# Attention scores from two float32r parts in the array's halves instead of three bfloat16 parts

**Profile.** The page is one execution under the profiler, slowest core; times in us unless marked ns, Lnnn a source line. Parts: engine busy times, 40 slices in busy tenths (PEclk is TensorE's granted clock), DMA queues, the critical chain, the costliest instruction groups (busy, mean ns, idle before and its releaser), DMA issues. The chain is left out here.

```text
span 843.8 us, 16826 instructions
## 1 busy us (share of the span) xinstructions
PE 702.2 (83%) x5102; PEld 389.9 (46%) x5102; DVE 523.7 (62%) x1296; ACT 458.3 (54%) x915; POOL 323.2 (38%) x436
## 2 busy tenths in 40 slices
PE   3399799879999969799999999999730999999900
PEld 1133344334544424354444544442320899999900
DVE  5298588657899858589987799881260122222246
ACT  4406466646667746466676666677500555555505
POOL 6011145112224543212555422156243255555556
PEclk9558899989999989899999999999955899999955
DMA  2524602540530452212054143001133987777464
GB/s 80 67 35 61 106 1 42 67 65 12 85 91 2 71 103 43 54 53 91 2 95 92 39 70 90 3 13 33 34 89 104 310 261 227 220 230 224 137 171 128
DMA packets 68674, 78.05 MB, mean 93 GB/s; under 512 B 9181, under 2 KB 50655, under 8 KB 68592
## 3 DMA queue, kind: packets, MB, share of 16 engines
q1 hardware_dynamic: 59824, 66.46, 34.5%
q0 software_dynamic: 4544, 8.47, 3.2%
q10 hardware_dynamic: 4224, 2.10, 1.0%
HBM read 43.88 MB, written 14.76 MB: 70 GB/s over the span
## 5 line engine op out<-in xcount | busy, mean ns | idle before, releaser
L629 ACT ACTIVATE pt<-ring_exp 128x512 f32<-128x512 f32 (+1 forms) x608 | 318.4, 577 | 223.9 <-PE ring_exp L1004 219.3
L713 DVE TENSOR_REDUCE neg<-ring_max 128x1 f32<-128x512 f32 (+3 forms) x608 | 365.9, 655 | 91.3 <-PE ring_max L991 46.7
L987 PE MATMUL ring_max<-k_st,q_st 96*128 96x512 bf16 (+3 forms) x768 | 247.0, 346 | 22.2 <-DMA k_st<-parts 14.4
L1004 PE MATMUL ring_exp<-q_st,k_st 99*128 99x512 bf16 (+3 forms) x768 | 226.8, 333 | 22.9 <-DMA q_st<-shift_t 19.1
L1020 PE MATMUL o_bank<-pt,v_aug 128*32 128x512 f32 (+3 forms) x1536 | 165.1, 503 | 1.4 <-POOL pt L519 0.8
L519 POOL TENSOR_SCALAR_AFFINE_SELECT pt<-pt 128x512 f32<-128x512 f32 x128 | 81.3, 636 | 213.3 <-ACT pt L629 211.5
L1004 PEld LDWEIGHTS ring_exp<-q_st,k_st 99*128 99x128 bf16 x768 | 70.4, 99 | 159.8 <-ACT pt L629 97.1
L987 PEld LDWEIGHTS ring_max<-k_st,q_st 96*128 96x128 bf16 x768 | 77.4, 101 | 74.0 <-DVE neg L713 37.1
L1258 POOL DMA_INDIRECT y_dram<-y_gated,dest_i x78 | 76.7, 983 | 80.7 <-DVE y_gated L1340 68.8
L991 PE MATMUL ring_max<-causal,ident_b 128*128 128x128 bf16 x512 | 104.4, 229 | 0.0
L1335 DVE TENSOR_TENSOR y_sum<-yp,w 128x256 f32<-128x256 f32 x39 | 16.6, 425 | 113.4 <-PE yp L1408 113.4
(11 more groups left out here) (132 smaller groups left out, 493.3 us busy)
## 6 DMA issues: line engine op xcount, KB each, us to landing
w<-in_w_all SPq DMA_DIRECT2D x39, 578.0 KB, 4.5
q_st<-parts SPq DMA_DIRECT2D x144, 64.0 KB
k_st<-parts SPq DMA_DIRECT2D x144, 64.0 KB
xin<-rows_dram SPq DMA_DIRECT2D x39, 130.0 KB, 2.8
rows<-x_dram SPq DMA_DIRECT2D x16, 256.0 KB, 3.0
x_t<-in_xT SPq DMA_DIRECT2D x4, 512.0 KB, 5.5
x_res<-in_x SPq DMA_DIRECT2D x4, 512.0 KB, 3.8
x_dram<-x SPq DMA_DIRECT2D x8, 256.0 KB, 2.3
```

What stands on the lines that cost most here:

```text
L629: act.activation(pt[:, slot, k * per_bank:(k + 1) * per_bank, 0:w], ring_exp[(FILL0[g] + k) % RING_EXP][:, 0:per_bank * w].rearrange("p (h ...
L713: dve.tensor_reduce(neg[:, q % 2, piece, h0:h0 + heads, i], ring_max[n % RING_MAX][:, 0:heads * w].rearrange("p (h w) -> p h w", w=w), AX. ...
L987: last = pe.matmul(out, q_st[q][0:SHIFT_ROW, h0 + h, P * i:P * (i + 1)], k_st[q][0:SHIFT_ROW, h0 + h, k0:k0 + w], start=True, stop=not diag)
L1004: last = pe.matmul(ring_exp[s % RING_EXP][:, h * w:(h + 1) * w], k_st[q][0:SHIFT_ROW + PARTS, k * per_bank + h, P * j:P * (j + 1)], q_st[q ...
```

**Timings so far.**

| | us |
|---|---|
| median of 3 runs (lowest to highest) | 847.84 (846.18 to 855.66) |
| the profiled execution, first to last instruction | 843.8 |
| TensorE busy | 702.2 (83%) |
| TensorE weight loads busy | 389.9 (46%) |
| VectorE busy | 523.7 (62%) |
| ScalarE busy | 458.3 (54%) |
| GpSimd busy | 323.2 (38%) |

**Reference program.**

```python
def attention(x, W_attn, b_attn, W_proj, b_proj):      # x: (4, 1024, 128), 16 heads of 8
    q, k, v = heads(split(x @ W_attn.T + b_attn))
    q, k = q * f, k * f                                # f: a factor by position and channel
    att = einsum('bhqd,bhkd->bhqk', q, k) / sqrt(8)
    att = softmax(where(causal, att, lowest))
    return merge(einsum('bhqk,bhkd->bhqd', att, v)) @ W_proj.T + b_proj

x = layernorm(x + attention(x, ...))
x = layernorm(x + moe(x, ...))   # top 2 of 8 experts, 128 -> 512 -> relu -> 128, gates by softmax
```

**Modification.**

`q` and `k` are each split into two parts: `high`, rounded to float32r by ScalarE, and what is left of them, by GpSimd. All four products of parts stand in 32 rows, and a row of zeros (for the maxima) or the rows of the shift follow. Heads 0 and 2 stand in partitions 0 to 63, heads 1 and 3 in partitions 64 to 127, and the order of banks is changed so that neighbouring banks use different halves. The mask of the maxima is added in two matmuls of 64 rows instead of one of 128. The fixed rows are written by DMAs at the start, and the three-part split of the maxima and the clears of `q_st` and `k_st` are gone. `v_aug` is packed closer.

```diff
+F32R = mybir.dt.float32r
...
-PARTS = 3
+PARTS = 2
 GRP = 32
-SHIFT_ROW = PARTS * GRP
+HALF = P // 2
+PAIR = HQ // 2
+ZERO_ROW = PARTS * PARTS * HD
+SHIFT_ROW = ZERO_ROW + 1
+V_PAD = GRP - HD - 1
+V_ROW = HQ * (HD + 1) + V_PAD + 1
...
-STACK_DMAS = 2 * PARTS * PARTS
+STACK_DMAS = 2 * 2 * PARTS * PARTS
...
+def heads_of(w, first):
+
+    groups = [[0, 2], [1, 3]] if w <= BANK // 2 else [[0], [1], [2], [3]]
+    return [groups[n ^ first] for n in range(len(groups))]
+
+
+def head_slice(heads):
+    return slice(heads[0], heads[-1] + 1, 2)
+
...
-            per_bank = BANK // w if w <= BANK // 2 else 1
-            for h0 in range(0, HQ, per_bank):
-                fills.append((i, piece, h0, per_bank, k0, w))
+            for heads in heads_of(w, 1):
+                fills.append((i, piece, heads, k0, w))
...
-            per_bank = BANK // w if w <= BANK // 2 else 1
-            groups.append((c, j, q0, w, P * j >= BANK * c, min(per_bank, HQ)))
+            groups.append((c, j, q0, w, P * j >= BANK * c, heads_of(w, 0)))
...
+    mask_l = sb("mask_l", [P, 2, P], BF16)
+    mask_r = sb("mask_r", [P, 2, P], BF16)
+    ones_f = sb("ones_f", [P, P], F32)
+    zeros_f = sb("zeros_f", [P, P], F32)
...
-    rest = sb("rest", [P, 2, T], F32)
-    parts = sb("parts", [P, 2, PARTS, T], BF16)
+    high = sb("high", [P, 2, T], F32R)
     v_st = sb("v_st", [P, TILES, C], F32)
-    v_aug = sb("v_aug", [P, QUADS, TILES, HQ, GRP], F32)
-    q_st = [sb(f"q_st{q}", [P, HQ, T], BF16) for q in range(QUADS)]
-    k_st = [sb(f"k_st{q}", [P, HQ, T], BF16) for q in range(QUADS)]
+    v_aug = sb("v_aug", [P, QUADS, TILES, V_ROW], F32)
+    q_st = sb("q_st", [P, QUADS, PAIR, T], F32R)
+    k_st = sb("k_st", [P, QUADS, PAIR, T], F32R)
...
-    neg_r = sb("neg_r", [P, HQ, TILES], F32)
-    shift = sb("shift", [P, PARTS, HQ, TILES], BF16)
-    shift_t = sb("shift_t", [PARTS * HQ * TILES, P], BF16)
+    shift = sb("shift", [P, 2 * 2, PARTS, PAIR, TILES], F32)
+    shift_t = sb("shift_t", [2 * PARTS * PAIR * TILES, P], F32)
...
+        def set_fixed_rows():
+
+            sp.wait_ge(const_set, 9)
+            for g in range(2):
+                r = HALF * g + ZERO_ROW
+                sp.dma_start(k_st[r + 1:r + 1 + PARTS, :, :, :].bitcast(F32), ones_f[:, :]).then_inc(fixed_rows, 16)
+                sp.dma_start(k_st[r:r + 1, :, :, :].bitcast(F32), zeros_f[0:HALF, :]).then_inc(fixed_rows, 16)
+                sp.dma_start(q_st[r:r + 1, :, :, :].bitcast(F32), zeros_f[0:HALF, :]).then_inc(fixed_rows, 16)
+            for g in range(2):
+                for f in range(2):
+                    sp.dma_start(mask_l[HALF * g:HALF * (g + 1), f, :], ident_b[HALF * f:HALF * (f + 1), :])\
+                      .then_inc(masks_in, 16)
+                    sp.dma_start(mask_r[HALF * g:HALF * (g + 1), f, :], causal[HALF * f:HALF * (f + 1), :])\
+                      .then_inc(masks_in, 16)
...
         def stack(b, q):
...
-            if first:
-                sp.wait_ge(q_clear, q + 1)
-                sp.wait_ge(q_clear_act if q else q_clear_dve, max(q, 1))
-            else:
+            if not first:
                 wait_apart(sp, CONSTS_IN, (split, 4 * b + 4), (exp_full, (4 * b + q - 3) * NEXP))
-            rows = slice(GRP * q, GRP * (q + 1))
             for part in range(PARTS):
                 if first:
-                    sp.wait_ge((high_part, mid_part, split)[part], 4)
-                for n in range(PARTS):
-
-                    r = GRP * part + HD * n
-                    sp.dma_start(q_st[q][r:r + HD, :, :], parts[rows, 0, part, :]).then_inc(stacked[q], 16)
-                    r = GRP * n + HD * part
-                    sp.dma_start(k_st[q][r:r + HD, :, :], parts[rows, 1, part, :]).then_inc(stacked[q], 16)
+                    sp.wait_ge((high_part, split)[part], 4)
+                source = (high[:, :, :].bitcast(F32), qk[:, :, :])[part]
+                for g in range(2):
+                    rows = source[GRP * q + GRP // 2 * g:GRP * q + GRP // 2 * (g + 1)]
+                    for n in range(PARTS):
+
+                        r = HALF * g + HD * (PARTS * part + n)
+                        sp.dma_start(q_st[r:r + HD, q, :, :].bitcast(F32), rows[:, 0, :]).then_inc(stacked[q], 16)
+                        r = HALF * g + HD * (PARTS * n + part)
+                        sp.dma_start(k_st[r:r + HD, q, :, :].bitcast(F32), rows[:, 1, :]).then_inc(stacked[q], 16)
         def shift_rows(b, q, at):
             sp.wait_ge(side_free, at + 1)
-            sp.dma_start(q_st[q][SHIFT_ROW:SHIFT_ROW + PARTS, :, :], shift_t[:, :]).then_inc(shift_in, 16)
+            for g in range(2):
+                r = HALF * g + SHIFT_ROW
+                sp.dma_start(q_st[r:r + PARTS, q, :, :].bitcast(F32), shift_t[GRP * g:GRP * (g + 1), :])\
+                  .then_inc(shift_in, 16)
...
+        set_fixed_rows()
         stack(0, 0)
...
-        def rest_of(b, which, c):
+        pool.memset(ones_f[:, :], 1.0).then_inc(const_set, 1)
+        pool.memset(zeros_f[:, :], 0.0).then_inc(const_set, 1)
+
+        def low_part(b, which, c):
             n = 4 * b + 2 * c + which
             cols = slice(BANK * c, BANK * (c + 1))
             pool.wait_ge(high_part, n + 1)
-            pool.tensor_tensor(rest[:, which, cols], qk[:, which, cols], parts[:, which, 0, cols], ALU.subtract)\
-                .then_inc(rest_done, 1)
-
-        def low_part(b, which, c):
-
-            n = 4 * b + 2 * c + which
-            cols = slice(BANK * c, BANK * (c + 1))
-            pool.wait_ge(mid_part, n + 1)
-            pool.tensor_tensor(parts[:, which, 2, cols], rest[:, which, cols], parts[:, which, 1, cols],
+            pool.tensor_tensor(qk[:, which, cols], qk[:, which, cols], high[:, which, cols].bitcast(F32),
                                ALU.subtract).then_inc(split, 1)
         def split_shift(u, u_parity):
-            old = neg[:, u_parity, 0, :, :]
             waits = [(neg_done, u + 1)]
             if not (isinstance(u, int) and u == 0):
-                waits += [(shift_in, 16 * u)]
+                waits += [(shift_in, 32 * u)]
             wait_apart(pool, CONSTS_IN, *waits)
-            pool.tensor_copy(shift[:, 0, :, :], old).then_inc(shift_step, 1)
-            pool.wait_ge(shift_step, 3 * u + 1)
-            pool.tensor_tensor(neg_r[:, :, :], old, shift[:, 0, :, :], ALU.subtract)\
-                .then_inc(shift_step, 1)
-            wait_apart(pool, CONSTS_IN, (shift_step, 3 * u + 2))
-            pool.tensor_copy(shift[:, 1, :, :], neg_r[:, :, :]).then_inc(shift_step, 1)
-            pool.wait_ge(shift_step, 3 * u + 3)
-            pool.tensor_tensor(shift[:, 2, :, :], neg_r[:, :, :], shift[:, 1, :, :], ALU.subtract)\
+            old = neg[:, u_parity, 0, :, :].rearrange("p (s g) i -> p g s i", g=2)
+            pool.tensor_copy(shift[:, 0:2, 0, :, :].bitcast(F32R), old).then_inc(shift_step, 1)
+            pool.wait_ge(shift_step, u + 1)
+            pool.tensor_tensor(shift[:, 0:2, 1, :, :], old, shift[:, 0:2, 0, :, :], ALU.subtract)\
                 .then_inc(shift_split, 1)
...
-            pool.tensor_copy(v_aug[:, q, :, :, 0:HD],
+            pool.tensor_copy(v_aug[:, q, :, 0:HQ * (HD + 1)].rearrange("p i (h d) -> p i h d", d=HD + 1)[:, :, :, 0:HD],
...
-        pool.wait_ge(const_set, 7)
-        for q in range(QUADS):
-
-            pool.memset(k_st[q][SHIFT_ROW:P, :, :].bitcast(U32), 0x3F803F80).then_inc(q_clear, 1)
-        pool.wait_ge(q_clear, QUADS)
+        pool.memset(shift[:, 2:4, :, :, :], 0.0).then_inc(const_set, 1)
+        pool.memset(v_aug[:, :, :, :], 0.0).then_inc(v_aug_set, 1)
         for c, which in CHUNKS:
-            rest_of(0, which, c)
+            low_part(0, which, c)
         pool.wait_ge(v_aug_set, 1)
-        pool.memset(v_aug[:, :, :, :, HD:HD + 1], 1.0).then_inc(v_aug_set, 1)
+        pool.memset(v_aug[:, :, :, 0:HQ * (HD + 1)].rearrange("p q i (h d) -> p q i h d", d=HD + 1)[:, :, :, :, HD:],
+                    1.0).then_inc(v_aug_set, 1)
...
-        def middle_part(b, c, which):
+        def high_part_of(b, c, which, at):
             cols = slice(BANK * c, BANK * (c + 1))
-            act.wait_ge(rest_done, 4 * b + 2 * c + which + 1)
-            act.activation(parts[:, which, 1, cols], rest[:, which, cols], ACT.Copy).then_inc(mid_part, 1)
+            act.wait_ge(side_free, at + 1)
+            act.activation(high[:, which, cols], qk[:, which, cols], ACT.Copy).then_inc(high_part, 1)
...
-        act.wait_ge(const_set, 4)
-        for q in range(1, QUADS):
-            for st in (q_st[q][:, :, :], k_st[q][0:SHIFT_ROW, :, :]):
-                rows = st.shape[0]
-                ins = act.activation(st.rearrange("p h t -> p (h t)").bitcast(F32),
-                                     zero[0:rows, :].to_broadcast([rows, HQ * T // 2]), ACT.Copy)
-            ins.then_inc(q_clear_act, 1)
-            if q == 1:
-                for c, which in CHUNKS:
-                    middle_part(0, c, which)
```

(97 more changed lines are left out.)

1 line of the change is left out of this document (removed).

**Predicted.** TensorE was taken to pace the attention before the change, with VectorE's work limiting the gain after it. The sum was 848 - 64 (attention) + 5 (start) - 4 (dropped clears and third part) = 785 us, range 745 to 850.

**After the run.** Run time went up by 19.4%.

| | before | after |
|---|---|---|
| median | 847.81 us | 1024.43 us (4 runs, 1006.53 to 1032.66) |
| ratio to before | 1 | 1.1945, 95% interval 1.1863 to 1.2026 |
| profiled execution | 843.8 us | 1018.4 us |
| mean granted clock of TensorE over the span | 0.905 | 0.687 |

A forecast was written before the change was run, and what follows sets the result against it.

The forecast's parts named there:

- busy 196 of 200 us at the full granted clock: Attention, 400 to 600 us of the kernel before: TensorE sets the pace, with VectorE busy 149 and ScalarE 140 us.
- The halves really run together: Attention's score matmuls: each takes 33 to 35 rows in one half of the array while its neighbour uses the other.
- up to half of the score time: Attention: scores take about 245 us of TensorE's 549 us; up to half, 120 us, leaves if float32r costs one pass.
- The start: Before the first matmul: fourteen small DMAs come ahead of it, taken as some 5 us more.
- the dropped clears and the dropped third part: Clears and third part of the split no longer done: about 4 us given back.
- The gain that VectorE leaves: Attention: VectorE's 428 us at about 88% busy make some 485 us instead of 549, a gain of 64 us.
- the doubled mask matmuls: Mask matmuls in the attention: their doubling, like the four-byte weights, stays in the slack TensorE gets; no separate time given.
- The rival that the prediction named: Attention: halves don't overlap, four-byte loads show, 848 + 77 = 925 us; slower by over 1% in any way had chance 0.17.

**Why the prediction was wrong.**

The prediction was 785 us, with 745 to 850 as its range; the kernel took 1024 us.

- **The main cause is TensorE's clock, which the prediction held at full speed.** It read "busy 196 of 200 us at the full granted clock" from the kernel before and left the clock out of the sum and of its rivals. In the changed kernel TensorE was busy 390 us of a stretch of 400 us, but at a granted clock of 0.68 against 0.97; with only the levels 0.5 and 1.0, about 64% of that stretch ran at 1.2 GHz, (1 - 0.68) / 0.5, where it had been 6%. With zero rows added, so that each float32r matmul read 62 or 64 rows instead of 33 or 35 and nothing else in the attention changed, the clock was 0.95 and the kernel took 848.7 us instead of 1024.4, 1.00 times the kernel before instead of 1.19 times: the whole loss went.
- **The rows are shown from the other side as well.** The kernel before, with only the rows of its bfloat16 score matmuls cut from 96 and 99 to 33 and 36, fell from 0.97 to 0.56 in clock and took 1237 us. The Trainium skill, page "TensorE: Matmul & The Clock Gate", section "What's actually happening", says that the gate follows how busy TensorE has been; here the records' busy time doesn't show it, since it was 390 of 400 us at a clock of 0.68 and 377 of 400 us at 0.97.
- **But it is not the rows alone.** The changed kernel, reading the same 33 and 35 rows as bfloat16, kept a clock of 0.91 and took 840.6 us. The second pair of a run of 512-column matmuls came 239 ns after the first, with float32r 337 ns. Fewer rows and float32r came together in the change, and undoing either one brought the clock back. Whether float32r did its part by the looser sequence or in another way, and what exactly the chip counts, was not settled.
- **"The halves really run together" was right, "up to half of the score time" was not.** The trace shows a matmul of each half starting within 10 ns of the other. The prediction's sum took two matmuls of 512 columns at half of the 0.44 us before, 0.22 us. At the full clock that nearly holds for the later pairs of a run of score matmuls, 0.24 us; but the second pair comes 0.34 us after the first, where bfloat16 has 0.24.
- **What is missing is as long as float32r's weight loads take longer.** This extra 97 ns or so at the start of a run is the same at 384 columns, and weight loads in float32r took 192 ns in the mean with the clock mostly up, those in bfloat16 95 to 97 ns; so it is put down to the load, which no run tested apart. With bfloat16 on top of the zero rows the kernel took 819.6 us instead of 848.7, so this term was worth 29 us. The Trainium skill, page "TensorE: Matmul & The Clock Gate", section "Weight-path perf modes — Fast Weight Load (FWL) and DoubleRow", says that the fast weight load has no gain in float32; it does not name float32r, and the 192 against 95 ns agree. The Trainium skill, page "TensorE: Matmul & The Clock Gate", section "Part 3: Packing small matmuls — row/col tiling", says that a weight load overlaps a running matmul only where the row groups differ. The trace does not agree: in the kernel before, whose score matmuls all read the same 96 to 99 rows, those of 128 columns followed each other every 55 to 60 ns, though each had a load of its own of 99 ns in the mean.
- **The start was mis-sized.** The prediction put it at 5 us more, less 4 us for the dropped clears and the dropped third part; it grew by 12.3 us, from 67.4 to 79.7 us up to the first scores of the exponentials. The first matmul waited for the last of fourteen new DMAs until 19.4 us, where it had started at 8.5 us.
- **The gain that VectorE leaves was mis-sized.** The prediction put VectorE's work at 428 us of an attention of 549 us and let the attention end when VectorE is busy for 88% of it, a share that no row showed: a gain of 64 us. With zero rows and bfloat16, so with the clock up and the pairs close, VectorE was busy 401 of the 464 us in which both kinds of scores run, 87%, so the share was nearly right. But before, that stage had been 501 us with 404 us of VectorE, so it gave only 38 us. The 30 us of maxima alone and the 33 us of exponentials alone became 31 and 32 us.
- **What stays open** beside these: what the doubled mask matmuls cost was not measured apart.
- **The rival that the prediction named was not what happened.** It was halves that do not overlap and four-byte weight loads that show, 0.05 us on each of 1,536 matmuls, at 925 us. The halves overlap, and float32r with the clock up only took the gain away: 848.7 us at a clock of 0.95, level with before.

**What to carry to other kernels.**

Before a matmul is cut to fewer rows, ask what clock the engine will be granted afterwards, and read it in the stretch: here the full clock was lost while TensorE was recorded as busy all the time, and rows of zeros, which left the distances of the matmuls as they were, bought most of it back. Weigh a four-byte type by the distances of matmul starts, not only by passes: here the passes ran as close as in two bytes, but each run of matmuls began with about 0.1 us more, as much as the weight load was longer. Take a gain from overlap only for the stage whose length it can change: the 63 us of this attention with one kind of scores alone did not get shorter.

**What the runs showed of the hardware that was not expected.**

Six kernels with the same score matmuls by number and width, in the stretch from 100 to 500 us (the distance is the median time that two matmuls of 512 columns take at the high clock, by their starts in the trace: the first two of a run of score matmuls, then the next two; in the second row from five or six runs only, since its clock was rarely high):

```
scores read                          two of 512: first, then    granted clock    time
96 and 99 rows, bfloat16, no halves     445, 437 ns                 0.97        848 us
33 and 36 rows, bfloat16, no halves     446, 437 ns                 0.56       1237 us
33 and 35 rows, float32r, halves        337, 241 ns                 0.68       1024 us
62 and 64 rows, float32r, halves        337, 234 ns                 0.95        849 us
33 and 35 rows, bfloat16, halves        239, 230 ns                 0.91        841 us
62 and 64 rows, bfloat16, halves        239, 230 ns                 0.97        820 us
```

The clock of a TensorE that is busy by the records moved from 0.68 to 0.95 with rows that hold nothing but zeros, at the same number and nearly the same distance of matmuls. The prediction had no place for this. How much the clock lost with the rows differed with the distance: 0.41 without halves, at 437 to 446 ns (0.97 to 0.56), 0.27 in float32r halves, at 234 to 337 ns (0.95 to 0.68), and only 0.06 in bfloat16 halves, at 230 to 239 ns (0.97 to 0.91).
